# A LoRA product moved into the idle quarter of TensorE, and one more FFN put off to the end

**Trace summary.** How to read it: one execution, slowest core, us unless ns; L and a number is a source line. 1 busy time by engine, 2 the same in 40 slices (tenths; PEclk the granted TensorE clock), 3 DMA queues, 4 the chain that set the end, 5 groups by cost and what they waited for, 6 DMA issues and landing times.

```text
span 1072.5 us, 26614 instructions
## 1 busy us (share of the span) xinstructions
PE 1040.7 (97%) x10453; PEld 737.0 (69%) x10453; DVE 600.8 (56%) x1308; ACT 368.8 (34%) x487; POOL 133.0 (12%) x103
## 2 busy tenths in 40 slices
PE   6799989999999999999999999999999999999997
PEld 5668666776858667586776858668586776857643
DVE  5854757375473745638275473645628365373556
ACT  4556453151321514224151322504224151332334
POOL 1202020010111102011010111102011010111103
PEclk9899998999999999999999999999999999999999
DMA  9998974453446434454443445434454354443123
GB/s 306 330 370 207 271 196 127 118 157 91 108 125 156 128 84 129 118 152 125 115 152 88 115 125 152 132 84 114 129 157 125 102 151 96 121 125 92 35 54 80
DMA packets 138072, 151.34 MB, mean 141 GB/s; under 512 B 71569, under 2 KB 111122, under 8 KB 136114
## 3 DMA queue, kind: packets, MB, share of 16 engines
q1 hardware_dynamic: 123778, 123.19, 43.2%
q10 hardware_dynamic: 14256, 27.63, 7.7%
HBM read 87.16 MB, written 8.39 MB: 89 GB/s over the span
## 4 chain that ended last, share of the span: by engine, by line
issue 75%; POOL 9%; PE 9%; DMA 3%; DVE 2%; ACT 1%; SPq 1%; ACTq 0%; POOLq 0%; DVEq 0%
POOL act_area L1464 9%; PE ps_o L555 1%; PE ps_o L556 1%; PE ps_o L557 1%; DMA b_gu<-b_lo 1%; PE ps_u L752 1%; DMA w_area<-in_wgT 1%; DMA w_area<-in_wuT 1%; PE ps_g L734 0%; PE ps_g L626 0%; PE ps_u L628 0%; DVE wsum L1392 0%; SPq L416 0%; PE ps_u L556 0%; PE ps_g L556 0%
## 5 line engine op out<-in xcount | busy, mean ns | idle before, releaser
L1464 POOL TENSOR_TENSOR act_area<-gact,act_area 128x512 f16<-128x512 f32 x96 | 118.5, 1234 | 885.7 <-DVE act_area L1208 885.7
L1205 DVE SCALAR_TENSOR_TENSOR gact<-ps_u,gact 128x512 f32<-128x512 f32 x64 | 43.8, 685 | 193.3 <-ACT gact L921 193.3
L555 PE MATMUL ps_g<-x_hi,wg_hi 128*128 128x256 f16 (+1 forms) x508 | 139.5, 275 | 9.1 <-DVE wg_lo L1113 8.6
L556 PE MATMUL ps_g<-x_lo,wg_hi 128*128 128x256 f16 (+1 forms) x508 | 139.5, 275 | 0.0
L557 PE MATMUL ps_g<-x_hi,wg_lo 128*128 128x256 f16 (+1 forms) x508 | 139.4, 274 | 0.0
L555 PE MATMUL ps_u<-x_hi,wu_hi 128*128 128x256 f16 (+1 forms) x508 | 138.9, 274 | 0.0
L556 PE MATMUL ps_u<-x_lo,wu_hi 128*128 128x256 f16 (+1 forms) x508 | 138.8, 273 | 0.0
L557 PE MATMUL ps_u<-x_hi,wu_lo 128*128 128x256 f16 (+1 forms) x508 | 138.8, 273 | 0.0
L555 PE MATMUL ps_o<-wd_both,act_area 128*128 128x512 f16 (+1 forms) x352 | 133.6, 380 | 2.5 <-POOL act_area L1464 1.0
L557 PE MATMUL ps_o<-wd_both,act_area 128*128 128x512 f16 (+1 forms) x352 | 133.4, 379 | 0.0
L556 PE MATMUL ps_o<-wd_both,act_area 128*128 128x512 f16 (+1 forms) x352 | 133.3, 379 | 0.0
(11 more groups left out here) (203 smaller groups left out, 2133.6 us busy)
## 6 DMA issues: line engine op xcount, KB each, us to landing
b_raw<-in_b_all SPq DMA_DIRECT2D x120, 204.0 KB, 3.9
b_gu<-b_hi SPq DMA_DIRECT2D x30, 688.0 KB, 5.5
qhT_area<-in_a_d_all SPq DMA_DIRECT2D x128, 88.0 KB, 2.1
b_gu<-b_lo SPq DMA_DIRECT2D x15, 688.0 KB, 8.3
x_stage<-in_xc SPq DMA_DIRECT2D x16, 512.0 KB, 3.6
xres<-in_x SPq DMA_DIRECT2D x30, 256.0 KB, 2.8
out<-xres SPq DMA_DIRECT2D x30, 256.0 KB, 2.6
x_stage<-in_a_gu_all SPq DMA_DIRECT2D x112, 64.0 KB, 2.6
```

Source lines behind the costliest of these rows:

```text
L555: pe.matmul(psum_out, l_hi, r_hi, start=first, stop=False)
L556: pe.matmul(psum_out, l_hi, r_lo, start=False, stop=False)
L1205: v.scalar_tensor_tensor(out=a, in0=banks[bank][1][0:M, 0:n * CH], scalar=gate_unscale * ACT_SCALE, in1=a, op0=ALU.mult, op1=ALU.mult).the ...
L1464: nc.gpsimd.tensor_tensor(act_lo[0:M, 2 * p:2 * p + n].rearrange("p a n -> p (a n)"), gact[0:M, p % 2, 0:n].rearrange("p a n -> p (a n)"), ...
```

**Starting point.**

| what | value |
|---|---|
| median of three runs | 1074.06 us |
| the profiled execution's own time | 1074.31 us |
| its span | 1072.5 us |
| TensorE (PE) busy | 1040.7 us, 97% |
| its weight loads (PEld) | 737.0 us, 69% |
| VectorE (DVE) busy | 600.8 us, 56% |
| ScalarE (ACT) busy | 368.8 us, 34% |
| GpSimd (POOL) busy | 133.0 us, 12% |
| mean granted TensorE clock | 0.994 |
| one chunk of the loop | 64.59 us (494.39 to 558.98) |

**Reference program.**

```python
def lora_add(base, inp, A, B):                       # each of 128 blocks of 32 rows has its own expert
    t = jnp.einsum('bri,bni->bnr', A[0][lora_indices], inp)              # LoRA A, rank 16
    return base + jnp.einsum('bor,bnr->bno', B[0][lora_indices], t) * 0.5
gate = lora_add(jnp.einsum('bnh,fh->bnf', x, W_gate), x, A_gate, B_gate)  # H = 512, F = 1376
up   = lora_add(jnp.einsum('bnh,fh->bnf', x, W_up),   x, A_up,   B_up)
act  = jax.nn.silu(gate) * up
cond = lora_add(jnp.einsum('bnf,hf->bnh', act, W_down), act, A_down, B_down)
# FFN with 8 bit activations (one scale a row) and ternary weights (one scale a matrix)
g, u = bitlinear(cond, w_gate), bitlinear(cond, w_up)
return x + bitlinear(jnp.square(jax.nn.relu(g)) * u, w_down)
```

**Patch.**

- LoRA A of gate and up is made transposed, t with the rank on the partitions. The last tile of F is 96 wide; it is cut into three matmuls of 32 weight columns each, and LoRA A of the same operand goes into the last 32 columns of the array, one matmul of 64 streamed columns for each of four groups of two experts. The pair of that tile comes first in a chunk (`nth`), and `lora_a` with it.
- t needs no turn: VectorE masks, rounds and stores it straight into the three lanes (`t_gu_lanes`), while TensorE does pair 0; LoRA B then reads 96 rows instead of 128. The lanes of B lie in blocks of 32 partitions instead of every fourth one, and the clearing of unused rows goes.
- Two FFNs (chunks 0 and 1) are kept for the tail instead of one; chunk 2 carries no FFN. The tail has 18 blocks instead of 12, with three of its six down products between them. The last chunk's q is turned by DMA instead of TensorE.
- At the start TensorE runs 30 matmuls on ones, and the first tile takes its three products in the order in which their operands are made. The order of the weight loads and roundings of the first three chunks is changed to fit.

```diff
-            def lora_a(i):
+            def lora_a(i, beside=True):
                 pe.wait_ge(s_agu_lo, i + 1)
                 pe.wait_ge(s_xhi, i + 1)
                 pe.wait_ge(s_xlo, i + 1)
-                for s in range(TILES):
-                    rows = slice(P * s, P * s + P)
+                for c in range(G2):
+                    to = banks[3][c]
                     for k in range(KH):
-                        a = [a_gu[:, h, TBAT * s:TBAT * s + TBAT, k, :] for h in range(2)]
-                        mm = split_products(ps_x[:, s * P:(s + 1) * P], x_hi[:, k, rows], x_lo[:, k, rows],
-                                            a[0], a[1], k == 0, k == KH - 1)
+                        for n, (h, x_half) in enumerate(((0, x_hi), (0, x_lo), (1, x_hi))):
+                            w = gu_tile((wg, wu)[c][h], KF - 1)
+                            for at in range(0, FL if beside else 0, RT):
+                                pe.matmul(to[at:at + RT, 0:CH], w[:, k, at:at + RT], x_half[:, k, :],
+                                          start=(k == 0 and n == 0), stop=False)
+                            for g in range(GRP):
+                                own = slice(g * TG, (g + 1) * TG)
+                                mm = pe.matmul(to[FL:P, own],
+                                               a_gu[:, h, 2 * g:2 * g + 2, :, k, c].rearrange("p b r -> p (b r)"),
+                                               x_half[:, k, own], start=(k == 0 and n == 0 and g == 0),
+                                               stop=(k == KH - 1 and n == 2 and g == GRP - 1))
                     mm.then_inc(s_a, 1)
-
-            def turn_t_gu(i):
...
+            def t_gu_lanes(i):
+                own = mask_d[0:RT, :].unsqueeze(1).broadcast_to([RT, GRP, TG])
+                for c in range(G2):
+                    n = G2 * i + c + 1
+                    dve.wait_ge(s_a, n)
+                    v.scalar_tensor_tensor(out=t_gu[:, c].rearrange("p (g n) -> p g n", g=GRP),
+                                           in0=banks[3][c][FL:P, 0:CH].rearrange("p (g n) -> p g n", g=GRP),
+                                           scalar=T_UNSCALE, in1=own, op0=ALU.mult, op1=ALU.mult).then_inc(s_tm, 1)
+                    dve.wait_ge(s_tm, n)
+                    v.tensor_copy(tst_gu[0:RT, c], t_gu[:, c]).then_inc(s_thi, 1)
+                    v.tensor_copy(tst_gu[RT:2 * RT, c], t_gu[:, c])
+                    dve.wait_ge(s_thi, n)
+                    v.tensor_tensor(tst_gu[2 * RT:3 * RT, c], t_gu[:, c], tst_gu[0:RT, c],
+                                    ALU.subtract).then_inc(s_tst, 1)
...
-        STEPS = [("p", 0, 0), ("p", 1, 1), ("p", 2, 2), ("f", 0, 0), ("p", 3, 1), ("f", 1, 2), ("p", 4, 0),
-                 ("f", 2, 1), ("p", 5, 2), ("f", 3, 0), ("f", 4, 1), ("f", 5, 3)]
+        STEPS = [("p", 5, 3), ("p", 0, 0), ("p", 1, 1), ("p", 2, 2), ("f", 0, 3), ("p", 3, 0), ("f", 1, 1), ("f", 2, 3),
+                 ("p", 4, 2), ("f", 3, 0), ("f", 4, 1), ("f", 5, 3)]
+        LONE_STEPS = [("p", 5, 3), ("p", 0, 0), ("p", 1, 1), ("p", 2, 2), ("p", 3, 3), ("p", 4, 0)]
+        TAIL = [(n, t) for n in (0, 1, None) for t in range(FSTEPS)]
+        TAIL_DOWN = {9: 0, 12: 1, 15: 2}
...
+            def first_steps(i):
+                lora_a(i)
+                dense_pair(0, 0)
+                pe.wait_ge(s_bgu, 16 * SLOT * (i + 1))
+                pe.wait_ge(s_tst, G2 * (i + 1))
+                lora_pair(PAIRS - 1, 3)
+                lora_pair(0, 0)
...
+            def raise_clock():
+                pe.wait_ge(s_ones, 1)
+                some = ones.bitcast(F16)
+                for _ in range(30):
+                    pe.matmul(ps_o[1][:, 0:2 * P], some[:, 0:P], some, start=True, stop=True)
...
                 for s in range(TILES):
                     rows = slice(P * s, P * s + P)
...
-                if not last:
-                    lora_a(i + 1)
                 down(i, 1)
-                if not last:
-                    turn_t_gu(i + 1)
+                down_lora(i)
                 if beside:
-                    down_lora(i)
-                    ffn_down(i - 1, 0)
-                    ffn_down(i - 1, 1)
+                    ffn_down(i - KEPT, 0)
+                    ffn_down(i - KEPT, 1)
```

More of the change, by code:

```diff
@@ L55, in adaln_ffn @@
     LAST = NCH - 1
+    KEPT = 2
     T_UNSCALE = 1.0 / 16.0
@@ L127, in adaln_ffn @@
         qT = sb("qT", [P, TILES, KH, P], BF16)
-        qT_kept = sb("qT_kept", [P, TILES, KH, P], BF16)
+        qT_kept = [sb(f"qT_kept{n}", [P, TILES, KH, P], BF16) for n in range(KEPT)]
         stage = sb("stage", [P, TILES * F + TILES * KF * P // 2], F32)
@@ L152, in adaln_ffn @@
         a_gu_first = w3_area[:, THERE * PIECE:(THERE + 1) * PIECE]
-        id16 = sb("id16", [P, P], F16)
-        idb = sb("idb", [P, P], BF16)
-        mask = sb("mask", [P, 2, G2, R], F32)
+        idb = b_raw[:, 0:P // 2].bitcast(BF16)
         mask_d = sb("mask_d", [P, TG], F32)
-        ones = sb("ones", [P, P], F32)
+        ones = xres[:, 0, 0:P]
         idx = sb("idx", [1, NB], I32)
-        small = sb("small", [P, 64], F32)
-        free = iter(range(0, 64))
+        small = sb("small", [P, 72], F32)
+        free = iter(range(0, 72))
         def columns(n):
@@ L167, in adaln_ffn @@
         dmax, dclip, drec, dscale = [columns(TILES) for _ in range(4)]
-        dx, dx2k, hunit, hmax, hclip, hrec, hscale, ounit = [columns(2 * TILES) for _ in range(8)]
+        dx, dx2k, hunit, hmax, hclip, hrec, hscale, ounit = [columns((1 + KEPT) * TILES) for _ in range(8)]
         wsum3, wmean, wscale = [columns(3) for _ in range(3)]
@@ L187, in adaln_ffn @@
         s_x = sem("x_in")
-        s_stage = [sem(f"stage_in{j}") for j in range(SLOTS)]
+        s_stage = [sem(f"stage_in{j}") for j in range(SLOTS + 1)]
         s_agu = sem("a_gu_in")
@@ L236, in adaln_ffn @@
         s_qhT = [sem(f"qhT{i}_made") for i in range(TILES)]
-        s_qhT_tail = [sem(f"tail_qhT{n}_made") for n in range(4)]
+        s_qhT_tail = [sem(f"tail_qhT{n}_made") for n in range(TAIL_N)]
         s_hmax_tail = sem("tail_block_max_made")
@@ L240, in adaln_ffn @@
         s_hch_tail = sem("tail_h_scale_steps")
-        s_hr_tail = [sem(f"tail_h{n}_rounded") for n in range(4)]
-        s_qh_tail = [sem(f"tail_qh{n}_made") for n in range(4)]
-        s_qT_last = sem("last_qT_made")
+        s_hr_tail = [sem(f"tail_h{n}_rounded") for n in range(TAIL_N)]
+        s_qh_tail = [sem(f"tail_qh{n}_made") for n in range(TAIL_N)]
         s_act = sem("act_made")
@@ L278, in gu_width @@
             return min(F, (t + cnt) * P) - t * P
-        LEFT = [max(k for k in range(2 * NP) if k % SLOTS == j) - NP for j in range(HERE)]
-        assert LEFT[0] >= 0 and LEFT == list(range(LEFT[0], LEFT[0] + HERE))
+        SECOND = list(range(NGU, NP)) + list(range(NGU))
+        STAY = [10, 0, 1, 2, 3]
+        LEFT = [SECOND[max(k for k in range(2 * NP) if k % SLOTS == j) - NP] for j in STAY]
+        assert LEFT == SECOND[12:17] and max(LEFT) < NGU
         THIRD = LEFT + [n for n in range(NP) if n not in LEFT]
         place = {n: at for at, n in enumerate(THIRD)}
+        GU_SLOTS, D_SLOTS = [SLOTS] + STAY, [1, 2, 3, 0]
+        third_slot = {n: j for n, j in zip(LEFT, STAY)}
+        prior, third_arrival = {}, {}
+        holds = {j: (n, (NP + SECOND.index(n)) // SLOTS + 1) for n, j in zip(LEFT, STAY)}
+        for at, n in enumerate(THIRD[len(LEFT):]):
+            late = n - NGU
+            j = D_SLOTS[late % len(D_SLOTS)] if late >= 0 else GU_SLOTS[at % len(GU_SLOTS)]
+            third_slot[n] = j
+            prior[n], before = holds.get(j, (None, 0))
+            third_arrival[n] = before + 1
+            holds[j] = n, before + 1
         def slot_of(rnd, n):
-            return place[n] % HERE if rnd == 2 else (rnd * NP + n) % SLOTS
+            if rnd == 2:
+                return third_slot[n]
+            return (NP + SECOND.index(n) if rnd else n) % SLOTS
         def arrivals(rnd, n):
[L291 to L294, removed]
+            if rnd == 2 and n in prior:
+                return third_arrival[n]
+            return (NP + SECOND.index(n) if rnd else n) // SLOTS + 1
         def slot_mem(j):
@@ L362, in adaln_ffn, with nth @@
-        TAIL_ROWS = [(True, 0), (True, 1), (False, 0), (False, 1)]
+        def nth(i, p):
+            return p if isinstance(i, int) and i == 0 else (p + 1) % PAIRS
+        TAIL = [(n, t) for n in (0, 1, None) for t in range(FSTEPS)]
+        TAIL_ROWS = [(n, row) for n in (0, 1, None) for row in range(TILES)]
+        TAIL_DOWN = {9: 0, 12: 1, 15: 2}
         TBANKS = 3
         CUT = 8 * P
-        FFNS = NCH - 2
+        FFNS = NCH - 1 - KEPT
         FBASE = FSTEPS * FFNS
         RBASE = TILES * FFNS
+        assert len(TAIL) <= NP and len(TAIL_ROWS) == TAIL_N
@@ L375, in adaln_ffn @@
-        ROUND_THIRD = [THIRD[10:12], THIRD[12:14], THIRD[14:16], THIRD[16:20], (), ()]
+        ROUND_LATER = [THIRD[0:4], THIRD[4:6], THIRD[6:8]]
```

(162 more changed lines are left out.)

526 lines of the change are left out of this document (244 added, 282 removed).

**Outcome.** Change in run time: +18.2%.

The changed kernel took 1272.20 us (median of 4, 1265.58 to 1276.71) against 1075.13 us of the kernel before beside it: a ratio of 1.182, 95% interval 1.175 to 1.190. It is slower by 197 us.

What follows compares the result with a forecast made beforehand. TensorE, busy 97% of the span, was taken to bound the kernel. Savings of 0.9 us in each of 15 chunks (13.5 us), 3 us from the third chunk, none from start and tail gave 1057 us, range 1045 to 1068.

Steps and rivals of the forecast that it cites:

- what leaves TensorE's queue comes off the end: Loop: TensorE, busy 97% of the span, runs without gaps, so work removed shortens the kernel; 0.9 us a chunk, 13.5 us.
- The block of the last tile with LoRA A at 3.4 us: Each of 15 chunks: 24 groups of seven matmuls take 3.4 us instead of 4.3, saving 0.9 us.
- at most 27 ns behind the one before: Four small matmuls sharing a quarter: 16.3 ns each, or three at 27 if they hold the queue; 114 to 146 ns a group.
- a shared limit on streamed columns: Rival, last-tile block: quarters share a column limit; 0.26 us a group, 6.3 a chunk, about 1102 us; slower by over 1%: 0.09.
- The first three chunks: 3 us back: Third chunk loses its FFN; the stretch from 107 to 172 us, with 4.8 us without TensorE work, gives back 3 us.
- the start without gain: Kernel start: an earlier, warm start mostly becomes a longer wait for LoRA B's rows; no gain, counted together with the tail.
- The tail without gain or loss: Kernel end: six more FFN steps, followed slowly by ScalarE and VectorE, partly filled by down products; no gain with the start.
- t would be ready behind 5.2 us of dense work: Loop: t of gate and up has 5.2 us of dense TensorE work to hide behind, which should do.

**Why the prediction was wrong.**

The prediction was 1057 us, 17 us faster; measured were 1272 us, 197 us slower. The main cause of the loss is the new place of LoRA B's rows in SBUF: blocks of 32 neighbouring partitions instead of every fourth. The copies into it land in 13.6 and 19.3 us instead of 5.5 and 8.3, and with nothing but these rows spread over every third partition the changed kernel took 1134.4 instead of 1272.2 us (the rows then no longer match the lanes of t, so this kernel tells only times). 129 us of the loss lie in the loop, and there the place alone does not make it: the copies must also be issued later, as the change issues them. Point by point:

- **That what leaves TensorE's queue comes off the end.** The step took it for granted that TensorE would go on without gaps. It does not: in each of the twelve chunks of the loop it waits 3.5 to 7.7 us, mostly 6 to 7, for the turned qh (the FFN's quantized activations, turned by DMA for its down product), 77.8 us in all, and its clock falls at the wait (0.69 in the product behind it, 7.1 us instead of 4.9). The lanes of B were not costed at all. Two things make the wait, and either one taken away ends it. The copies are slow by their place; and they are issued 46.9 us into a chunk instead of 37.2, as the new order of the steps delays the conversion of LoRA A's weights, for which the DMA queue waits. With that conversion put one pair earlier, copies as slow as ever, a chunk took 66.6 us instead of 75.7 (but for the first), and the kernel 1171.7 us. With the blocks in the kernel before, the copies were as slow (13.8 and 19.5 us), and its loop chunks stayed at 64.6 us.

  The Trainium skill, "SBUF — State Buffer", section "Door 1: The DMA port swizzle", says that DMA bandwidth depends on how many of 16 ports the partitions reach, and that bits 2 to 4 and bit 6 of the partition number choose the port. By its table 32 neighbours reach 8 ports and every fourth of 128 reaches all 16; the trace agrees in direction, and the measured factor, 2.3 to 2.5, is above the 2 that the count of ports gives. That the ports are the mechanism was not measured apart; that the place of the written partitions sets the landing time, was.

- **The block of the last tile with LoRA A at 3.4 us.** This is the last tile of F, its weights cut over three quarters of the array, with LoRA A in the fourth. It took 5.97 us, against 4.3 for what it replaced: 1.7 us lost a chunk, not 0.9 saved. The mis-sized term is the four matmuls of 64 columns in one quarter. The prediction let each take at most 27 ns behind the one before; they start 61 ns apart, four to a group of 0.245 us. A figure near it was in the profile before: the down LoRA's 132 matmuls at 16.3 ns go round four quarters, so each quarter is revisited every 65 ns, and the prediction read the 16.3 ns as a rate of issue in any order. The rival that it named, a shared limit on streamed columns, gave 0.26 us a group and so met the size, but for a wrong reason: in the kernel with B's rows spread, one matmul of 256 columns in the fourth quarter, the same 1,024 columns a group, took the group to 0.11 us, the block to 2.78, and the kernel 39 us down to 1095.2.

  The Trainium skill, "TensorEngine Tiling (Array Packing)", section "Restrictions and Gotchas", says that column tiling turns Fast Weight Load off. By that the small matmuls pay for their weights; the trace agrees in so far as 64 columns with a new 128-wide set of weights follow each other in 28 ns in the dense LoRA B product, and with a 32-wide one in the same quarter in 61 ns. No run here measures the load by itself.

- **The first three chunks: 3 us back, and the start without gain.** The down product of chunk 3 starts 50.6 us later, though an FFN of 14 us is gone from ahead of it. Spreading the rows took 31.8 us off; eleven loads of the FFN's weights on their way instead of four, on top of that, took another 18. The blocks of 32 partitions put into the kernel before cost it 37 us there, 24 of them in waits for the copies. Wrong in direction: slower copies and a shorter queue of loads made TensorE wait here, and the prediction costed neither. Even with both mended this part is no shorter than before (256.1 against 255.3 us), though about 14 us of work left it. With one LoRA A matmul a group it was 3.7 us shorter; the rest of these 15 us stays open.
- **The tail without gain or loss.** It held: 15.3 us longer with about 14 us more work.
- **That t would be ready behind 5.2 us of dense work.** It held: no wait of TensorE for t of gate and up is among its waits.

Spreading the rows gave 138 us, one LoRA A matmul a group 39 and eleven loads instead of four 16, the last two each on top of the first. They would add up to 193 of the 197 us; all three together were not run. The sum would bring the kernel back to the time before, not to the 17 us of gain that the prediction gave.

**What to carry to other kernels.**

When a layout changes, price the transfers that fill it before the instructions that it saves: a copy into 32 neighbouring partitions took 2.3 to 2.5 times as long here, and in the loop what stands behind it in the queue, not the copy itself, stopped the bounding engine. A wait in a loop can need two causes (slow, and late), so look at the slack of every transfer behind the reordered step and not only at the steps. When matmuls are packed into quarters of the array, look at how often one quarter is used again: four of 256 columns in four quarters took 0.11 us together, while four of 64 columns in one quarter took 0.245 us, and held up the three beside them.

**What the runs showed of the hardware.**

- Four matmuls of 256 columns with 32-wide weights, one in each quarter of the array, take together 0.11 us, the time of one dense matmul; matmuls of 64 columns with new 32-wide weights start 61 ns apart in one quarter, and 16.3 ns apart when they go round four quarters, which is 65 ns a quarter. All of it is at the 2.4 GHz level (granted clock 1.00).
- The landing time of a copy from one part of SBUF to another followed the written partitions in all kernels: 5.5 and 8.3 us for every fourth of 128, 8.4 and 11.9 for every third of 96, 13.6 and 19.3 for 32 neighbours, at the same bytes.
- A wait of 6.4 us ahead of the FFN down product was followed by a granted clock of 0.69 in it (610.86 to 618.00), where the same 22 matmuls of the kernel before had 1.00 (513.60 to 518.50).
